# The last attention block of a fused attention and expert kernel: buffers of the weights and values, and the order of the first two experts' steps

### What does this kernel compute?

```python
local_scores = jnp.where(adj_matrix, (masked_x @ Wlq) @ (xn @ Wlk).T * scale, -1e9)   # xn = layernorm(x)
max_score = jnp.maximum(jnp.max(local_scores, axis=1, keepdims=True), jnp.maximum(global_scores, es))
le, ge, ee = (jnp.exp(s - max_score) for s in (local_scores, global_scores, es))
denom = jnp.sum(le, axis=-1, keepdims=True) + ge + ee
res = le / denom @ (xn @ Wlv + blv) + ge / denom * gV + ee / denom * (masked_x @ Wev + bev)
x1 = x + jnp.maximum(res, masked_x)
x2 = layernorm(x1)
tok = layernorm(x2) * ln_g + ln_b ; x_attn = tok @ attn_w.T + attn_b + x2
h = gelu(x_attn_of_expert_e @ fc1_w[e].T + fc1_b[e])
y = h @ fc2_w[e].T + fc2_b[e]
out = x1 + gelu(y @ next_w.T + next_b)
```

### Which lines change?

In the last block the low part is written in place over the tile's own score slot (`low_scores` lies on `scores`), and the whole exponential too, so that `p_hi`, `p_all` and `p_lo` together become seven high buffers (`p_late`, seven slots at the same address). ScalarE runs up to five tiles ahead of TensorE instead of two. The values of the last 26 tiles (13 pairs) no longer all pass the ring: ten pairs go into `e_hi` and `e_lo` (the experts' weight buffers, which lie on the turned keys), three into the ring. The steps that prepare expert 0 are moved, mostly earlier, and the first steps of expert 1 (projection, residual, moments) are moved from expert 0's loop into steps 23 to 31 of the last block. Two halves of expert 1's weights are loaded at steps 29 and 31. The stores of block 6 are made later. ScalarE's and GpSimd's steps move with those shown here (not shown: for instance `high_weights(0, j)` at steps 24 to 29 instead of 25 to 29 and after the block, and the load of the Gelu table at step 27 instead of after the block). Buffers that now lie on low parts in the score slots wait for `pv_done`, not for `pall_ready`.

```diff
@@ -141,6 +143,8 @@
         p_hi = rings("p_hi", [P, 3, CH], fp32r)
         p_all = rings("p_all", [P, 2, CH])
         p_lo = rings("p_lo", [P, 2, CH], fp32r)
+        p_late = nc.alloc_sbuf_tensor_at("p_late", [P, LATE, CH], fp32r, offset=flow_at)
+        low_scores = nc.alloc_sbuf_tensor_at("low_scores", [P, SLOTS, CH], fp32r, offset=slots_at)
         v_in = rings("v_in", [P, VRING, 2, 2 * D], fp32r)
...
         def load_values(sp, i):
-            sp.dma_start(v_in[:, i % VRING].bitcast(fp32),
-                         v_dram[2 * i % KT:2 * i % KT + 2].rearrange("t p c -> p t c")).then_inc(v_loaded[i % VRING], 16)
+            home, loaded, _ = values_at(i)
+            sp.dma_start(home.bitcast(fp32), v_dram[2 * i % KT:2 * i % KT + 2].rearrange("t p c -> p t c")).then_inc(loaded, 16)
...
+        IN_HIGH = PAIRS - 13
+        IN_LOW = IN_HIGH + HB // 2
+        AGAIN = IN_LOW + HB // 2
+
+        def values_at(i):
+
+
+            if i < IN_HIGH:
+                return v_in[:, i % VRING], v_loaded[i % VRING], 16 * (i // VRING) + 16
+            if i < IN_LOW:
+                j = i - IN_HIGH
+                return e_hi[:, 2 * j:2 * j + 2], high_loaded[j], 16
+            if i < AGAIN:
+                j = i - IN_LOW
+                return e_lo[:, 2 * j:2 * j + 2], low_loaded[j], 16
+            if i < PAIRS - 2:
+                r = i - HB
+                return v_in[:, r % VRING], v_loaded[r % VRING], 16 * (r // VRING) + 16
+            if i == PAIRS - 2:
+                return e_hi[:, HB - 2:HB], high_loaded[-1], 32
+            return e_lo[:, HB - 2:HB], low_loaded[-1], 32
+
+        def values_free(i):
+
+
+            if i < IN_HIGH:
+                return 2 * i - 4
+            if i < AGAIN:
+                return 0
+            if i < PAIRS - 2:
+                return 2 * (i - AGAIN + IN_HIGH - VRING) + 2
+            return 2 * (IN_LOW if i == PAIRS - 2 else AGAIN)
+
+        def high_part(y):
+            return p_hi[:, y % 3] if y < LAST else p_late[:, (y - LAST) % LATE]
+
+        def low_part(y):
+            return p_lo[:, y % 2] if y < LAST else low_scores[:, y % SLOTS]
+
+        def whole_part(y):
+            return p_all[:, y % 2] if y < LAST else scores[:, y % SLOTS]
+
+        def ahead(i):
+
+            return 2 if i < 0 else min(LATE - 2, 3 + i // 2)
+
+        def exponentials_in(t):
+
+            i = t - LAG - LAST
+            return [y for y in range(LAST + i + ahead(i - 1), LAST + i + ahead(i) + 1) if 0 <= y < TILES]
+
+        def weighed(slot):
+
+
+            return TILES - SLOTS + slot + 4
...
+                def first_loads(i):
+                    if i == -5:
                         sp.wait_ge(score_done, TILES)
                         sp.wait_ge(masked, TILES)
+                        load_turned(0)
                         sp.dma_start(uT_hi[:, :, :].bitcast(fp32), uhi_dram[0]).then_inc(u_loaded, 16)
-                    if t == TILES + 1:
+                    if i == -3:
                         sp.dma_start(uT_lo[:, :, :].bitcast(fp32), ulo_dram[0]).then_inc(u_loaded, 16)
                         sp.dma_start(coef4[:, :, :], coef_dram[0]).then_inc(u_loaded, 16)
-                    if t == TILES + 3:
-                        load_turned(0)
-                    if t == TILES + 6:
-                        sp.wait_ge(pall_ready, freed(4))
+                    if i == -2:
+                        sp.dma_start(w_hi[:, WLV:WEV + 1].bitcast(fp32), whi_dram[:, WLV:WEV + 1]).then_inc(w_back, 16)
+                    if i == 0:
+                        load_late_values(IN_HIGH)
+                        sp.dma_start(w_lo[:, WLV:WEV + 1].bitcast(fp32), wlo_dram[:, WLV:WEV + 1]).then_inc(w_back, 16)
+                    if i == 1:
+                        sp.wait_ge(pv_done, weighed(2))
                         sp.dma_start(kt[:, :, :], kt_dram[0]).then_inc(kt_loaded, 16)
-                    if t == TILES + 5:
-                        sp.dma_start(w_hi[:, WLV:WEV + 1].bitcast(fp32), whi_dram[:, WLV:WEV + 1]).then_inc(w_back, 16)
-                    if t == TILES + 7:
-                        sp.dma_start(w_lo[:, WLV:WEV + 1].bitcast(fp32), wlo_dram[:, WLV:WEV + 1]).then_inc(w_back, 16)
-                    if t == TILES + 9:
+                    if i == 2:
+                        load_late_values(IN_HIGH + 1)
                         load_rows(0)
-                    if t == TILES + 13:
-                        sp.dma_start(w_hi[:, WATT].bitcast(fp32), whi_dram[:, WATT]).then_inc(w_back, 16)
-                        sp.dma_start(w_lo[:, WATT].bitcast(fp32), wlo_dram[:, WATT]).then_inc(w_back, 16)
-                    if t in (TILES + 15, TILES + 17, TILES + 19, TILES + 21):
-                        load_weights(0, (t - TILES - 15) // 2)
-                    if t == TILES + 23:
+                    if i == 4:
+                        load_late_values(IN_HIGH + 2)
+                    if i == 5:
+                        load_late_values(IN_HIGH + 3)
+                    if i == 6:
+                        load_late_values(IN_LOW)
+                        sp.dma_start(w_hi[:, WATT].bitcast(fp32), whi_dram[:, WATT]).then_inc(w_attend, 16)
+                        sp.dma_start(w_lo[:, WATT].bitcast(fp32), wlo_dram[:, WATT]).then_inc(w_attend, 16)
+                    if i in (8, 9, 10):
+                        load_late_values(IN_LOW + i - 7)
+                    if i in (9, 10, 11):
+                        load_late_values(AGAIN + i - 9)
+                    if i == 12:
+                        save(0)
+                        load_tokens(1)
+                    if i in (13, 14, 15, 16):
+                        load_weights(0, i - 13)
+                    if i == 17:
+                        load_late_values(PAIRS - 2)
+                    if i == 22:
+                        load_late_values(PAIRS - 1)
                         sp.dma_start(w_hi[:, WNEXT].bitcast(fp32), whi_dram[:, WNEXT]).then_inc(w_late, 16)
                         sp.dma_start(w_lo[:, WNEXT].bitcast(fp32), wlo_dram[:, WNEXT]).then_inc(w_late, 16)
-                        sp.dma_start(nextb_b[:, :], next_b.partition_broadcast(P)).then_inc(rows_back, 16)
-                    if t == TILES + 25:
-                        save(0)
-                    if t == TILES + 27:
-                        load_tokens(1)
+                        sp.dma_start(nextb_b[:, :], next_b.partition_broadcast(P)).then_inc(w_late, 16)
+                    if i in (29, 31):
+                        load_weights(1, (i - 29) // 2)
+
+                def load_late_values(i):
+                    wait(sp, pv_done, values_free(i))
+                    load_values(sp, i)
...
                 def low_weight(y):
                     pool.wait_ge(phi_ready, y + 1)
                     pool.wait_ge(pall_ready, y + 1)
-                    wait(pool, pv_done, y - 1)
-                    nc.gpsimd.tensor_tensor(out=p_lo[:, y % 2], in0=p_all[:, y % 2], in1=p_hi[:, y % 3].bitcast(fp32),
+                    if y < LAST:
+                        wait(pool, pv_done, y - 1)
+                    nc.gpsimd.tensor_tensor(out=low_part(y), in0=whole_part(y), in1=high_part(y).bitcast(fp32),
                                             op=ALU.subtract).then_inc(plo_ready, 1)
...
                 def late_low(y):
                     dve.wait_ge(phi_ready, y + 1)
                     dve.wait_ge(pall_ready, y + 1)
-                    wait(dve, pv_done, y - 1)
-                    nc.vector.tensor_tensor(p_lo[:, y % 2], p_all[:, y % 2], p_hi[:, y % 3].bitcast(fp32), ALU.subtract).then_inc(late_low_ready, 1)
...
                 def beside(i):
-                    if i == 9:
+                    if i == 8:
                         combine(0, 0)
                         combine(0, 1)
-                        residual(0, 0)
-                    if i == 10:
+                    if i == 9:
                         combine(0, 2)
                         combine(0, 3)
-                        moments(0, 0)
-                    if i == 11:
-                        residual(0, 1)
-                    if i == 12:
-                        moments(0, 1)
-                    if i in (14, 16):
-                        normalise(0, (i - 14) // 2)
+                    if i in (10, 11):
+                        residual(0, i - 10)
+                        moments(0, i - 10)
+                    if i in (13, 14):
+                        normalise(0, i - 13)
+                    if i == 16:
+                        low_normed(0, 0)
                     if i == 18:
-                        low_normed(0, 0)
+                        attended(0, 0)
+                    if i == 19:
+                        low_normed(0, 1)
                     if i == 20:
-                        attended(0, 0)
-                    if i == 21:
-                        low_normed(0, 1)
-                    if i == 23:
                         low_input(0, 0)
-                    if i == 25:
```

(131 more changed lines are left out.)

56 lines of the change are left out of this document (29 added, 27 removed).

### What does the profiler show before the change?

One profiled execution on the slowest core, in us unless ns is written; L12 is line 12 of the kernel. 1 busy time (PEld: TensorE's weight loads), 2 busy tenths in 40 slices (PEclk: granted clock), 3 DMA queues, 4 the chain that ended last, 5 costly groups with the idle time before them and its releaser, 6 DMA issues.

```text
span 1128.0 us, 15919 instructions
## 1 busy us (share of the span) xinstructions
PE 1055.0 (94%) x5060; PEld 877.8 (78%) x5060; DVE 846.9 (75%) x1523; ACT 559.3 (50%) x994; POOL 712.7 (63%) x713
## 2 busy tenths in 40 slices
PE   5877899999999999999999999998759899999997
PEld 4655688888888888888888888876647788888886
DVE  4668988788888888878878978978516866677653
ACT  5544244444444444444444544465635566665674
POOL 4656586687677777777768767676444345545441
PEclk8998999999999999999999999999989999999999
DMA  8594543443543453444444435467716456554521
GB/s 265 189 338 151 184 135 135 142 156 130 161 158 131 154 163 123 145 160 145 139 141 158 162 99 178 143 220 267 262 41 224 153 203 231 193 190 154 206 75 56
DMA packets 102086, 187.70 MB, mean 166 GB/s; under 512 B 10226, under 2 KB 41843, under 8 KB 101747
## 3 DMA queue, kind: packets, MB, share of 16 engines
q1 hardware_dynamic: 102002, 186.69, 49.4%
HBM read 147.29 MB, written 30.98 MB: 158 GB/s over the span
## 4 chain that ended last, share of the span: by engine, by line
PE 80%; DVE 8%; issue 4%; DMA 4%; POOL 3%; ACT 1%; SPq 1%; DVEq 0%; POOLq 0%; ACTq 0%
PE u_ps L1378 19%; PE s_ps L50 11%; PE s_ps L52 11%; PE s_ps L51 11%; PE u_ps L1385 10%; PE u_ps L50 2%; PE u_ps L52 2%; PE u_ps L51 2%; DMA v_scratch<-vst 1%; PE mb_ps L50 1%; PE mt_ps L50 1%; PE mt_ps L52 1%; PE mb_ps L51 1%; PE mb_ps L52 1%; PE mt_ps L51 1%
## 5 line engine op out<-in xcount | busy, mean ns | idle before, releaser
L597 POOL TENSOR_TENSOR p_lo<-p_all,p_hi 128x512 fp32r<-128x512 f32 x247 | 325.4, 1317 | 192.7 <-PE u_ps L1385 126.5
L1126 ACT ACTIVATE p_hi<-scores 128x512 fp32r<-128x512 f32 x256 | 161.7, 632 | 358.1 <-DVE scores L754 337.4
L1378 PE MATMUL u_ps<-p_hi,v_in 128*128 128x512 f32 x1024 | 278.4, 394 | 7.5 <-DMA v_in<-v_scratch 6.7
L768 DVE TENSOR_TENSOR scores<-s_ps,bias 128x512 f32<-128x512 f32 x256 | 175.7, 686 | 96.5 <-PE s_ps L52 85.1
L1378 PEld LDWEIGHTS u_ps<-p_hi,v_in 128*128 128x128 f32 x1024 | 191.9, 189 | 47.7 <-DMA v_in<-v_scratch 7.5
L50 PE MATMUL s_ps<-q_hi,lnT_hi 128*128 128x512 f32 x512 | 202.1, 395 | 11.3 <-DVE scores L768 8.4
L52 PE MATMUL s_ps<-q_hi,lnT_lo 128*128 128x512 f32 x512 | 199.9, 390 | 0.0
L51 PE MATMUL s_ps<-q_lo,lnT_hi 128*128 128x512 f32 x512 | 199.8, 390 | 0.0
L754 DVE TENSOR_TENSOR scores<-scores,mb_ps 128x512 f32<-128x512 f32 x256 | 171.7, 677 | 0.8 <-PE mb_ps L1404 0.8
L590 POOL TENSOR_SCALAR bias<-adj 128x512 f32<-128x512 uint8 x256 | 164.3, 643 | 12.1 <-DVE scores L768 12.1
L782 DVE TENSOR_TENSOR kept_ps<-kept_ps,scores 128x512 f32<-128x512 f32 x232 | 162.3, 699 | 8.0
(11 more groups left out here) (192 smaller groups left out, 1646.0 us busy)
## 6 DMA issues: line engine op xcount, KB each, us to landing
v_in<-v_scratch SPq DMA_DIRECT2D x128, 512.0 KB, 3.7
adj<-in_adj SPq DMA_DIRECT2D x64, 256.0 KB, 3.8
raw<-in_wffn SPq DMA_DIRECT2D x32, 512.0 KB, 4.9
v_scratch<-vst SPq DMA_DIRECT2D x8, 1024.0 KB, 5.6
mx<-in_mx SPq DMA_DIRECT2D x18, 256.0 KB, 6.8
xg<-in_x SPq DMA_DIRECT2D x8, 512.0 KB, 5.7
mg_raw<-in_mxT SPq DMA_DIRECT2D x16, 256.0 KB, 3.9
uhi_scratch<-uT_high SPq DMA_DIRECT2D x8, 512.0 KB, 2.7
```

The source lines that it names most:

```text
L597: nc.gpsimd.tensor_tensor(out=p_lo[:, y % 2], in0=p_all[:, y % 2], in1=p_hi[:, y % 3].bitcast(fp32), op=ALU.subtract).then_inc(plo_ready, 1)
L768: nc.vector.tensor_tensor(scores[:, t % SLOTS], s_ps[t % 3][:, :], bias[:, t % 2], ALU.add).then_inc(masked, 1)
L1126: nc.scalar.activation(p_hi[:, y % 3], scores[:, y % SLOTS], ACT.Exp, scale=SCALE).then_inc(phi_ready, 1)
L1378: nc.tensor.matmul(u_ps[d][:, :], v_in[:, i % VRING, x % 2, at:at + P], p_hi[:, x % 3], start=k == 0 and part == 0, stop=False)
```

### What were the times without the change?

| | before |
|---|---|
| median of 3 runs | 1129.22 us (1128.89 to 1129.46) |
| profiled execution | 1129.78 us, its span 1128.0 us |
| PE busy over the span | 1055.0 us (94%) |
| DVE, ACT, POOL busy | 846.9, 559.3, 712.7 us |
| chain that ended last | PE 80%, DVE 8%, issue 4%, DMA 4%, POOL 3% |
| PE busy in slices 27 to 30 of 40 (tenths) | 7, 5, 9, 8 |

### What was expected?

No engine was taken as the limit on average in the last block and expert 0; work order and few buffers were. 1129 - 20 (waits) - 4 (clock) gave about 1105 us, 8 times in 10 between 1095 and 1116.

### What happened to the run time?

New time over old: 0.9871, so faster.

| | before | after |
|---|---|---|
| median | 1129.34 us (4 runs, 1128.89 to 1134.73) | 1115.19 us (4 runs, 1113.44 to 1120.12) |
| ratio | | 0.9871, 95% interval 0.9826 to 0.9916 |
| profiled execution, its span | 1129.78, 1128.0 us | 1113.44, 1111.6 us |
| PE busy over the span | 1055.0 us | 1058.7 us |

A forecast was written before the change was run, and what follows sets the result against it.

The forecast's parts named there:

- The 6.7 us for values goes.: Last block: TensorE's 6.7 us of waits for values vanish, since values in idle buffers are requested many tiles ahead.
- Most of the 3.7 us for low parts goes.: Last block: in-place low parts and seven high buffers remove most of TensorE's 3.7 us wait for GpSimd's low parts.
- 20 us of 28 come back, VectorE keeps some 8.: Last block and expert 0: of 28.1 us without TensorE work, some 20 us return; VectorE's dense work keeps some 8.
- The clock comes closer to 1.00, I count 4 us.: Last block and expert 0: shorter gaps raise TensorE's granted clock from 0.94 and 0.96; 7 us at most, 4 counted.
- Transfers queue in one order and hold the values.: Last block, strongest way to slower: an early wait in SyncE's queue delays values; about 1136 us, thought unlikely (slower: 0.04).

### Why was the prediction right, and where its sum was off?

The forecast was 1105 us, 24 us less than before, between 1095 and 1116 us. Measured were 1115.2 us, 14.2 us less: the direction and the mechanism were right. The size was 10 us short of the forecast and only 0.8 us inside the range, so the range held by little.

**Main cause.** TensorE stood still for 28.1 us in the last block and expert 0. It stands still for 12.8 us in the same work now. These 15.3 us are the gain; the rest about cancels: for the same matmuls TensorE was busy for 3.1 us less in the block and expert 0, and 3.9 us more behind them. With the steps of experts 0 and 1 put back in the old order, and the new buffers and loads kept, only 7.3 us of some 16 us were left. So about half of the gain needs the new order. That is a rough share: the new buffers with the old order also brought a wait of 7.3 us for expert 0's input, which the kernel before doesn't have. The clearest part is one wait of 5.0 us: expert 1's projection stood right behind expert 0's first hidden block and waited for the split of its input into a high and a low part. That split stood behind expert 0's first hidden block on ScalarE and behind expert 0's weights on GpSimd. With expert 1's first steps alone put back into expert 0 the gap stayed away and expert 0 took 33.7 us; with the split put back as well a gap of 4.9 us returned, expert 0 took 38.4 us, and GpSimd stood idle ahead of the split until ScalarE had rounded the rows. So it was ScalarE's order that held it there.

**"The 6.7 us for values goes."** It went. With the values put back in the ring of three a wait of 3.7 us returned, and the kernel took 3.8 to 4.7 us more.

**"Most of the 3.7 us for low parts goes."** It went, but with the small rings put back, though TensorE waited 11.9 us for low parts, the kernel took just 1.5 to 2.4 us more, which is within the noise: the waits for VectorE's chain, 4.1 and 2.0 us in the changed kernel, were gone in that run.

**"20 us of 28 come back, VectorE keeps some 8."** This term was too large by 5 us. VectorE's part was about right: 9.2 us of waits name it (4.1 and 0.7 for the normalised rows `xn` and `xf`, 2.0 for the projection's sum `res`, 1.3 and 1.1 for the low parts `h_lo` and `nT_lo`). The rest is the start of the block (1.8 us instead of 0.8, since ScalarE now makes two more exponentials before it copies the finished sums) and a wait of 1.6 us between experts 0 and 1 that the kernel before has too. VectorE's waits couldn't be moved away: with the transposes two steps later, or with the centring held up, the 4.1 us fell to 1.3 and 0.3 us and came back at the next links of the chain. The prediction didn't see that VectorE's own instructions stretch while GpSimd subtracts: with GpSimd's low parts cut to 16 of 512 columns, the time fell by 8 us more. That is an upper bound of what the stretching costs, since the low parts came earlier as well.

**"The clock comes closer to 1.00, I count 4 us."** This term came out at about nothing. Between 751 and 840 us the granted clock was 0.94 before and after, and in the next 45 us 0.96 and 0.97, but these windows hold different amounts of work. For the same 465 matmuls of the block and expert 0, TensorE was busy for 94.8 us before and for 91.7 us after (90.6 us in a second profile of the changed kernel): 3.1 to 4.3 us less, near what was counted. (The granted clock alone, 0.94 over 120.1 us against 0.95 over 100.5 us, makes some 2 us of the 3.1, an estimate.) What the prediction left out is the clock behind expert 0. It now falls there: expert 1 takes 41.2 us instead of 39.5, and the same 1409 matmuls up to the end take 3.9 us more (2.9 us in the second profile). With expert 1's first steps put back into expert 0 this loss was gone: the stretch from expert 0's end to the last matmul took 251.1 us, as before, against 254.0 to 254.9 us in the two profiles of the changed kernel. That kernel was just as fast as the changed one (1115.0 against 1114.9 us). Those moved steps, by themselves, bring nothing: they save the block and expert 0 some 1.4 us and lose 2.9 us of clock. Why the clock falls after a wait of 2.1 us in one case and not in the other stays open.

**"Transfers queue in one order and hold the values."** It didn't happen: there is no wait for values in the changed kernel.

### What carries over to other kernels?

Look for the engine queue in which a small step of the next stage stands behind work of this one: moving one split forward removed a gap of 5 us, while all the new value buffers were worth 3.8 to 4.7 us. Look on both engines that make the step: the last of them decides. The rows of waits are a stock, not a gain: 11.9 us of waits for low parts were worth some 2 us, because a second chain was late at the same points. Compare the clock by the busy time of the same matmuls, not by equal windows, and look behind the changed stretch too: here 3 to 4 us came back in it and as much was lost behind it.

### What did the runs show of the hardware?

- TensorE's granted clock fell to the lower of its two levels for part of several stretches (1.2 instead of 2.4 GHz; the mean of such a 4 us window was 0.57) behind waits as short as 1.8 and 2.1 us, and after other waits of the same 2.1 us it stayed at 1.00. In the ten profiles with expert 1's projection in the last block it fell at that place, and in the four with it in expert 0 it didn't; the moved matmuls run some 60 us ahead of the wait. (In one of the ten the wait was 3.1 us.)
- Four small VectorE instructions on two tensors in SBUF (`kt_out`) took 6.0 us in the last block, with GpSimd subtractions beside all of them, and 2.6 us at the end of expert 0, with one beside the first of them; the short ones took 474 ns each. A pair of normalisations took 2.66 us beside two subtractions and 0.72 us with none. The instruction `comb`, which reads one tensor from PSUM, kept its 474 ns.
- The same program's single times lay up to 6 us apart (1111.0 to 1117.4 us) on one chip, at mean granted clocks of 0.980 to 0.985. So a difference of 1 us between these versions is not shown to be one.
